# Last stage of an image network: two half-batches in one block, eight in-place slots

## What was changed

Both halves' logits stay resident, and the two blocks become one. Logits arrive in four column chunks, those of the first half from two queues. The eight largest of a row are taken from the eight largest of each chunk. The exponentials are taken twice, once in chunks for their sum (into two slots of x3 that are not yet used) and once in place for the masked product; the mask comes from a bfloat16 copy of the marked logits, chunk by chunk. The experts run with the pooled tokens stationary (four columns) and the weights moving, four experts in four groups of 32 columns. The addition of x3 is done in place in eight slots, loaded five chunks ahead. The second half's experts are placed between the products of chunks 16 to 26 of 56.

```diff
@@ phase_c: sizes, tiles, semaphores @@
-IMG = min(4, B)
+IMG = 4
 R = IMG * EC
-CK = TB if HW // TB % 2 == 0 else TB // 2
+CK = TB
 NK = HW // CK
+NT = B // IMG
+PER = IMG // 2 * NK
+LC = 4
+LW = HW // LC
+SLOT, LEAD = 8, 5
+NQ = EC // 4
+ZEROS, DV = IMG + NT + 2, LC + 1 + 3 + 3 + TOPK - 1
...
-    lt = sb("l", [R, HW])
-    gt = sb("g", [R, HW])
-    w1 = sb("w1", [C + 1, EC, HID])
+    lt = each("l", [R, HW])
+    w1 = sb("w1", [P, EC // 2, HID])
+    w1b = sb("w1b", [EC, HID])
+    chosen = sb("chosen", [R, HW], BF16)
...
+    hid_t = sb("hid_t", [P, NQ, HID])
+    hid = sb("hid", [P, 2 * NQ, 4 * IMG])
+    ot = sb("ot", [P, NQ, C])
...
-    xs = [sb(f"x{i}", [P, CK]) for i in range(2)]
-    ys = [sb(f"y{i}", [P, CK]) for i in range(2)]
+    xs = [sb(f"x{i}", [P, CK]) for i in range(SLOT)]
+    junk = xs[LEAD + 1:]
...
@@ phase_c: the two blocks, one per tile of four images, become one block @@
-    for tile in range(B // IMG):
...
+    def load_logits(eng, t, c, kk):
+        at = (t * IMG // 2 + kk) * HW + c * LW
+        eng.dma_start(lt[t][2 * EC * kk:2 * EC * (kk + 1), c * LW:(c + 1) * LW], logits[:, at:at + LW]).then_inc(l_loaded[t][c], 16)
+    def place_of(n):
+        return n // PER, n // NK, n % NK
...
+        @block.sync
+        def _(sp):
+            def load(n):
+                _, k, c = place_of(n)
+                if n in (LEAD + 1, SLOT - 1):
+                    sp.wait_ge(exp_ready[1], NK)
+                if n >= SLOT:
+                    sp.wait_ge(stored[n % SLOT], 16 * (n // SLOT))
+                sp.dma_start(xs[n % SLOT][:], x3[:, k * HW + c * CK:k * HW + (c + 1) * CK]).then_inc(x_loaded[n % SLOT], 16)
+            def store(n):
+                _, k, c = place_of(n)
+                sp.wait_ge(y_ready, n + 1)
+                sp.dma_start(out_v[k, :, c * CK:(c + 1) * CK], xs[n % SLOT][:]).then_inc(stored[n % SLOT], 16)
+            for c in range(LC):
+                load_logits(sp, 0, c, 0)
...
+            for t in range(1, NT):
+                for c in range(LC):
+                    for kk in range(2):
+                        load_logits(sp, t, c, kk)
+            for n in range(LEAD):
+                load(n)
+            for n in range(NT * PER):
+                if n + LEAD < NT * PER:
+                    load(n + LEAD)
+                store(n)
...
+        @block.scalar
+        def _(act):
+            a = nc.scalar.activation
+            def sums(t, lo, hi):
+                for c in range(lo, hi):
+                    if c > 1:
+                        act.wait_ge(exp_ready[t], c - 1)
+                    a(junk[c % 2][:], lt[t][:, c * CK:(c + 1) * CK], ACT.Exp, bias=neg[t][:],
+                      accum_out=parts[t][:, c:c + 1]).then_inc(exp_ready[t], 1)
+            def gates(t, lo, hi):
+                act.wait_ge(taken[t], 1)
+                for c in range(lo, hi):
+                    part = lt[t][:, c * CK:(c + 1) * CK]
+                    a(part, part, ACT.Exp, bias=neg[t][:]).then_inc(e_ready[t], 1)
+            for c in range(LC):
+                load_logits(act, 0, c, 1)
+            act.wait_ge(zeroed, ZEROS)
+            act.wait_ge(neg_ready[0], 1)
+            sums(0, 0, NK)
+            a(p8[0][:], top[0][:], ACT.Exp, bias=neg[0][:]).then_inc(e8_ready[0], 1)
+            gates(0, 0, 4)
+            pooled(0)
+            gates(0, 4, 9)
+            gelu(0, 0)
+            gelu(0, 1)
+            turned(0)
+            gates(0, 9, NK)
+            act.wait_ge(neg_ready[1], 1)
+            act.wait_ge(exp_ready[0], NK)
+            sums(1, 0, 5)
+            outputs(0)
+            mixer(0)
+            sums(1, 5, NK)
+            a(p8[1][:], top[1][:], ACT.Exp, bias=neg[1][:]).then_inc(e8_ready[1], 1)
+            pooled(1)
+            gates(1, 0, NK)
+            gelu(1, 0)
+            gelu(1, 1)
+            turned(1)
+            outputs(1)
+            mixer(1)
...
+        @block.vector
+        def _(dve):
...
+            def find(t):
+                for c in range(LC):
+                    dve.wait_ge(l_loaded[t][c], 32)
+                    link(t, v.max(some[t][:, TOPK * c:TOPK * (c + 1)], lt[t][:, c * LW:(c + 1) * LW]))
+                link(t, v.max(top[t][:], some[t][:]))
+                v.tensor_scalar(neg[t][:], top[t][:, 0:1], -1.0, None, ALU.mult).then_inc(neg_ready[t], 1)
+                link(t, v.max_index(idx[t][:], top[t][:], lt[t][:]))
+                link(t, v.tensor_copy(idf[t][:], idx[t][:]))
+                link(t, v.tensor_scalar(idf[t][:], idf[t][:], base[:, 0:1], float(t * IMG // 2 * HW), ALU.add, ALU.add))
+                v.tensor_copy(idx[t][:], idf[t][:]).then_inc(idx_ready[t], 1)
+            def take(t):
+                if t:
+                    dve.wait_ge(g_ready[t - 1], NK)
+                v.match_replace(chosen[:], top[t][:], lt[t][:], TAKEN).then_inc(taken[t], 1)
...
+            def gate(t, c):
+                part = slice(c * CK, (c + 1) * CK)
+                dve.wait_ge(taken[t], 1)
+                dve.wait_ge(e_ready[t], c + 1)
+                v.scalar_tensor_tensor(lt[t][:, part], chosen[:, part], 0.99 * TAKEN, lt[t][:, part],
+                                       ALU.is_le, ALU.mult).then_inc(g_ready[t], 1)
+            def pooling(t):
+                dve.wait_ge(exp_ready[t], NK)
+                link(t, v.tensor_reduce(tot[t][:], parts[t][:], AX.X, ALU.add))
+                link(t, v.reciprocal(rec[t][:], tot[t][:]))
+                dve.wait_ge(e8_ready[t], 1)
+                link(t, v.tensor_scalar(q8[t][:], p8[t][:], rec[t][:, 0:1], None, ALU.mult))
+                dve.wait_ge(gathered[t], 16 * TOPK)
+                link(t, v.tensor_scalar(pool_t[t][:, 0, :], rows[:, 0, :], q8[t][:, 0:1], None, ALU.mult))
+                for m in range(1, TOPK - 1):
+                    link(t, v.scalar_tensor_tensor(pool_t[t][:, 0, :], rows[:, m, :], q8[t][:, m:m + 1], pool_t[t][:, 0, :],
+                                                   ALU.mult, ALU.add))
+                m = TOPK - 1
+                for h in (1, 0):
+                    v.scalar_tensor_tensor(pool_t[t][:, h, :], rows[:, m, :], q8[t][:, m:m + 1], pool_t[t][:, 0, :],
+                                           ALU.mult, ALU.add).then_inc(pool_ready[t], 1)
+            find(0)
+            take(0)
+            pooling(0)
+            find(1)
+            for c in range(2):
+                gate(0, c)
+            for n in range(NT * PER):
+                if n < NK - 2:
+                    gate(0, n + 2)
+                if n == NK:
+                    pooling(1)
+                    take(1)
+                if PER - 2 <= n < PER + NK - 2:
+                    gate(1, n - PER + 2)
+                dve.wait_ge(y_prod, n + 1)
+                dve.wait_ge(x_loaded[n % SLOT], 16 * (n // SLOT + 1))
+                v.tensor_tensor(xs[n % SLOT][:], py[n % 2][:, 0:CK], xs[n % SLOT][:], ALU.add).then_inc(y_ready, 1)
...
+        @block.tensor
+        def _(pe):
...
+            def hidden(t, half):
+                pe.wait_ge(px_ready[t], 1)
+                if half:
+                    pe.wait_ge(gelu_ready[t], half)
+                by_expert = pool_x[t][:].rearrange("d (b e) -> d e b", e=EC)
+                for q in range(NQ // 2 * half, NQ // 2 * (half + 1)):
+                    at = q % (NQ // 2) * HID
+                    for g in range(4):
+                        x = 4 * q + g
+                        h = slice(C * half, C * half + C)
+                        dst = ph[32 * g:32 * g + IMG, at:at + HID]
+                        mm(dst, by_expert[h, x, :], w1[h, x % (EC // 2), :], start=True, stop=False)
+                        last = mm(dst, by_e[:, :, x], w1b[:], start=False, stop=True)
+                last.then_inc(h_ready[t], 1)
+            def turn_hidden(t):
+                pe.wait_ge(gelu_ready[t], 2)
+                for n in range(2 * NQ):
+                    last = mm(hid_p[:, 4 * IMG * n:4 * IMG * (n + 1)], hid_t[:, n // 2, P * (n % 2):P * (n % 2) + P], some_of,
+                              start=True, stop=True)
+                last.then_inc(ht_ready[t], 1)
+            def products(t, lo, hi):
+                pe.wait_ge(hid_ready[t], 1)
+                for q in range(lo, hi):
                     for h in range(2):
+                        for g in range(4):
+                            last = mm(po[32 * g:32 * g + IMG, q * C:(q + 1) * C], hid[:, 2 * q + h, IMG * g:IMG * (g + 1)],
+                                      w2[:, 4 * q + g, h, :], start=(h == 0), stop=(h == 1))
+                if hi == NQ:
+                    last.then_inc(o_ready[t], 1)
+            def gather_rows(t):
+                pe.wait_ge(ot_ready[t], 1)
+                for q in range(NQ):
+                    mm(pr, place[:, q, :], ot[:, q, :], start=(q == 0), stop=False)
+                mm(pr, by_e[:].rearrange("e b f -> e (b f)"), bias_e[:], start=False, stop=True).then_inc(pr_ready[t], 1)
+            turn(0)
```

(240 more changed lines are left out.)

65 lines of the change are left out of this document (5 added, 60 removed).

## What the kernel has to compute

```python
def _L1_ffn_ref(x, gate_w, gate_b, weight1, weight2):   # x: 8 images, 12544 tokens, 64 channels; E, H, K = 32, 256, 8
    logits = jnp.einsum('bsd,ed->bse', x, gate_w) + gate_b
    probs = jax.nn.softmax(logits, axis=1)              # over the tokens of an image
    vals, idx = jax.lax.top_k(probs.transpose(0, 2, 1), K)
    ...
    pooled = jnp.einsum('bked,bke->bed', gathered, topv)
    h = jnp.concatenate([pooled.transpose(1, 0, 2), ones], axis=-1)
    h = jax.nn.gelu(jnp.einsum('ebd,edh->ebh', h, weight1), approximate=False)
    h = jnp.concatenate([h, ones], axis=-1)
    out = jnp.einsum('ebh,eho->ebo', h, weight2)
    ...
    weighted = jnp.einsum('beo,bke->bkeo', out, topv).reshape(Bn, K * E, O)
    outputs = outputs.at[jnp.arange(Bn)[:, None], flat_idx].add(weighted)
    return outputs

x = x + _L0_conv_ref(_ln_c(x), ...)
t = _to_tokens(x); t = t + _L0_ffn_ref(_ln_t(t), ...); x = _from_tokens(t, x)
x = x + _L1_conv_ref(_ln_c(x), ...)
t = _to_tokens(x); t = t + _L1_ffn_ref(_ln_t(t), L1_ffn_gate_w, L1_ffn_gate_b, L1_ffn_weight1, L1_ffn_weight2)
x = _from_tokens(t, x)
```

## The kernel as it stood

| of the kernel before | |
|---|---|
| median of three runs | 8588.15 us |
| the profiled execution's own time | 8588.41 us |
| its span in the trace | 8586.6 us |
| first issue of a load of logits in `phase_c`, and the last such issue | 8107.7 and 8347.6 us |
| DMA share of the 16 engines, 8130 to 8160 us | 0.97, 154 GB/s |
| the same, 8160 to 8240 us | 0.19, 30 GB/s |
| VectorE's mask, L1515 (128 x 12544, one per block) | 13.20 us |
| ScalarE's exponentials, L1472 (128 x 12544, one per block) | 10.75 us |
| loads of x3, L1452, each 448 KB | 56, median 4.4 us from issue to landing |

### Its profile

The page is one execution under the profiler, slowest core; times in us unless marked ns, Lnnn a source line. Parts: engine busy times, 40 slices in busy tenths (PEclk is TensorE's granted clock), DMA queues, the critical chain, the costliest instruction groups (busy, mean ns, idle before and its releaser), DMA issues. The chain is left out here.

```text
span 8586.6 us, 102988 instructions
## 1 busy us (share of the span) xinstructions
PE 6282.9 (73%) x30668; PEld 2512.8 (29%) x30668; DVE 6791.2 (79%) x7924; ACT 4293.2 (50%) x5876; POOL 5185.6 (60%) x1723
## 2 busy tenths in 40 slices
PE   6888888888876777676776767777777777777455
PEld 3444444444431222222222222222222222222133
DVE  3555555555547999999999999999999999999634
ACT  1222222222225666666666666666666666666400
POOL 0000000000007999999999999999999999999500
PEclk8889889898977888888888888888888888888666
DMA  1111111111114655656556566565655656565553
GB/s 33 41 42 41 45 39 43 42 40 45 41 36 172 206 196 194 209 184 205 197 195 208 184 202 198 194 211 185 209 192 195 207 190 211 187 202 197 143 154 125
DMA packets 513971, 1253.45 MB, mean 146 GB/s; under 512 B 170085, under 2 KB 172297, under 8 KB 513673
## 3 DMA queue, kind: packets, MB, share of 16 engines
q1 hardware_dynamic: 513417, 1252.41, 45.2%
q0 software_dynamic: 512, 0.53, 0.0%
HBM read 943.30 MB, written 231.21 MB: 137 GB/s over the span
## 5 line engine op out<-in xcount | busy, mean ns | idle before, releaser
L1185 DVE TENSOR_TENSOR_SCAN b_h<-b_a,b_h 128x448 f32<-128x448 f32 x3584 | 3673.9, 1074 | 101.6 <-ACT b_a L1114 95.3
L1023 POOL TENSOR_TENSOR b_h<-b_h,b_ct 128x1792 f32<-128x1792 f32 x896 | 3571.1, 3989 | 279.6 <-DVE b_h L1185 265.8
L1114 ACT ACTIVATE b_a<-b_dts,decay 128x441 f32<-128x441 f32 x3584 | 2225.4, 629 | 1587.2 <-DVE b_h L1185 1560.3
L1035 POOL MEMSET b_seq<- 128x938 f32 x2 | 1.7, 880 | 2496.6 <-POOLq L798 2496.6
L1175 DVE TENSOR_TENSOR b_h<-b_dus,b_b 128x896 f32<-128x896 f32 x1344 | 1434.7, 1068 | 62.0 <-DMA b_dus<-d_dtu 60.6
L1282 PE MATMUL b_b<-b_rows,spread_b 16*128 16x512 f32 (+1 forms) x1792 | 567.6, 652 | 886.4 <-DVE b_h L1175 885.3
L1009 POOL TENSOR_TENSOR b_h<-b_dus,b_bt 128x896 f32<-128x896 f32 x448 | 933.9, 2085 | 44.8 <-DMA b_bt<-d_rows 28.1
L1290 PE MATMUL b_y<-b_h,fold 128*32 128x512 f32 (+1 forms) x7168 | 951.4, 658 | 8.1 <-POOL b_h L1023 8.1
L495 DVE TENSOR_TENSOR a_xg<-a_xd,a_pb 128x784 f32<-128x784 f32 x512 | 495.3, 967 | 519.4 <-PE a_pb L609 517.3
L1251 PE MATMUL b_w<-b_seq,w_conv 128*128 128x384 f32 (+1 forms) x896 | 557.4, 786 | 12.6 <-DMA b_seq<-b_seq 12.6
L1243 PE MATMUL b_w<-b_u,wx 128*64 128x512 f32 x448 | 361.1, 961 | 212.5 <-DVE b_dt L1207 212.5
(11 more groups left out here) (211 smaller groups left out, 8586.9 us busy)
## 6 DMA issues: line engine op xcount, KB each, us to landing
b_bt<-d_rows SPq DMA_DIRECT2D x448, 448.0 KB, 6.0
b_ct<-d_rows SPq DMA_DIRECT2D x448, 448.0 KB, 3.9
b_dts<-d_dt SPq DMA_DIRECT2D x448, 448.0 KB, 5.7
b_dus<-d_dtu SPq DMA_DIRECT2D x448, 448.0 KB, 6.2
a_xd<-a_xn SPq DMA_DIRECT2D x256, 196.0 KB, 3.4
d_dt<-b_dt SPq DMA_DIRECT2D x112, 448.0 KB, 2.5
d_dtu<-b_soft SPq DMA_DIRECT2D x112, 448.0 KB, 2.6
b_seq<-b_seq SPq DMA_DIRECT2D x112, 234.0 KB, 6.4
```

The source lines that it names most:

```text
L1023: nc.gpsimd.tensor_tensor(two, two, ct[t // 4 % 2][:].unsqueeze(1).broadcast_to([P, 2, TB]), ALU.mult).then_inc(hc_done, 2)
L1114: a(steps(bank(aa, k)), steps(half(dts[t % 4], k)), ACT.Exp, scale=decay[:, t % 4, t // 4:t // 4 + 1]).then_inc(a_done, 1)
L1185: v.tensor_tensor_scan(half(hh[t], k), bank(aa, k), half(hh[t], k), 0.0, ALU.mult, ALU.add).then_inc(h_done, 1)
```

## On the chip

Run time went down by 1.6%.

The changed kernel takes 8439.01 us in the median of four runs (8427.82 to 8474.92); the kernel before, timed beside it, takes 8584.35 us. That is 145 us less by the medians. The ratio of the runs is 0.9837, with a 95% interval of 0.9806 to 0.9868, which is 113 to 167 us. The profiled execution took 8443.99 us, and its span is 8442.2 us.

What follows compares the result with a forecast made beforehand. Mostly loads were taken to bound the loop, at 2.75 us a chunk: opening near 8222 us, then 39, 17, 68 and 77 (201 us) and a 5 us store end near 8428. Predicted 8430 us, range 8390 to 8485.

Steps and rivals of the forecast that it cites:

- The second block's load, passes and first layer leave the path: Last stage: the second block's 33.5 us logits load, 13.2 us VectorE passes and experts (first layer 27.5 us) leave the path.
- The loop opens about 114 us after the first load, since the first half's experts fit beside the second half's search: Before the product loop: second half's logits land near 8205 us, first half's experts fit meanwhile by overlapping; loop opens near 8222.
- Chunks 0 to 13 in 39 us and 28 to 55 in 77, with a last store of 5: Product loop without experts: transfers at about 350 GB/s set 2.75 us per chunk, above VectorE's and TensorE's work; then the store.
- VectorE stops for 17 us at chunk 14: Inside the product loop: VectorE leaves the sums for pooling and marking, 17 us.
- Chunks 14 to 27 in 68 us, 36 of them for the second half's experts: Inside the product loop: TensorE carries the second half's experts, 14 times 2.3 us and about 36 more, 68 us.
- Phases one and two keep their work: Ahead of the last stage, which ran from 8107.7 us before: the first two phases' work is unchanged.

## Looking back

### Why the prediction held, and which of its steps did not

The forecast was 8430 us with a range of 8390 to 8485, and 8439.01 us was measured. The time is held; the path to it is not, because errors cancelled. The opening of the stage took 47 us more than forecast. Against that stand 11 us less in the loop and a start of the stage 22 us earlier, which the change does not explain and which is luck.

The main cause of the outcome: x3 is loaded five chunks ahead, and the second half's search, exponentials and experts lie beside the first half's work. With the look-ahead cut to one chunk the last stage was 46 us longer, with the halves put one behind the other 47.5 us, and with both 102 us, of the 122 us by which the change shortened the stage (478.9 to 356.7 us). Against this stands a loss within the change. The experts' first layer runs without overlap, 60.5 us in the first half and 51.2 us in the second. With its products reordered it took 15.6 and 12.2 us, and the stage was another 78 us shorter (278.5 us; 8357.54 us for the kernel). As it stands in the change, the new form of the experts is slower than the old one: from the first matmul of the first layer to the first product of the loop the first half took 56.5 us before (8186.1 to 8242.6 us) and 87.7 us after (8159.2 to 8246.9 us).

Point by point:

- *The second block's load, passes and first layer leave the path.* Right in kind. One logits load and one search are left on the chain of waits ahead of the loop. The first half's pooled tokens were ready 72.7 us after the first load was issued, 67 forecast; the gathered rows landed 8.4 us after VectorE was free for them, while the second half's logits were being loaded.
- *The loop opens about 114 us after the first load, since the first half's experts fit beside the second half's search.* Wrong, by 47 us: it opened after 161.4 us. This is the step that failed: the overlap. The forecast took it from matmuls in the trace before that write 32 columns each (128 records of 755 ns in 19.9 us). Those all use 128 rows. The expert layer alternates 64 rows (a product) with 32 rows (its bias), and a step of 0.94 us held one matmul. When four products ran first and then four biases, such a step held four, and the layer took 15.6 us in the first half instead of 60.5. The loop then opened after 116.2 us. When neighbours never shared a column group but the height still alternated, the layer took 45.6 us, six steps for eight matmuls (6/8 of 60.5 is 45.4). So it is the change of height that blocks. The Trainium skill's page "TensorEngine Tiling (Array Packing)", section "Key Properties", says that a change of the tiling mode, not merely of the tile, drains TensorE. The trace agrees: neighbours of equal height overlapped, and neighbours of 64 and 32 rows did not.
- *Chunks 0 to 13 in 39 us and 28 to 55 in 77, with a last store of 5.* Mis-sized: 30 us, and 62 us with the store. The transfers ran at 398 GB/s in the last stretch, where the forecast took 2.75 us a chunk from 350 GB/s; in the last 12 chunks the pace was 2.2 us. In chunks with a mask it was not the transfers but VectorE that set it, at 2.0 us for a sum and a mask back to back.
- *VectorE stops for 17 us at chunk 14.* Right: 16.4 us from the last sum to the next.
- *Chunks 14 to 27 in 68 us, 36 of them for the second half's experts.* Too short, 87 us were measured, for the same reason as the opening: the sums stood still twice for 27.7 us, behind the two pieces of the first layer.
- *Phases one and two keep their work.* They do, but the stage began 22 us earlier in the profiled execution. The second of the two phases began up to 27 us apart in traces of kernels that share the first, so this part of the difference is not explained by the change.

The sum closes: 8428 forecast as the end of the span, 22 less for the start, 47 more for the opening, 11 less for the loop, gives 8442 us.

What stays open: the earlier start of the stage has no known cause. With the look-ahead and the order of the halves both undone 20 us of the gain were left, and these were not divided further. No run joined the reordered experts with an earlier start of the second half.

### What to carry to other kernels

Before counting on small matmuls to overlap, check that neighbours use the same number of rows as well as different column groups. Here a bias sent as its own matmul of another height broke every run of overlapping products, and grouping by height needed only a new order and gave 78 us. In a loop that loads, adds and stores, count how many chunks ahead the loads are issued: eight slots with a look-ahead of one ran at 3.1 us a chunk, and with five at 2.2 us. Work that is moved between the chunks of such a loop is free only as long as the chunks go on: here the loop stood still for 72 us of it (16.4 and twice 27.7), and the overlap of the halves was worth 47.5 us.

### What the runs showed of the hardware

- Matmuls with four stationary columns overlapped four to one when neighbours had equal height and different column groups (0.96 us for four with 64 rows and 256 moving columns, at the lower clock), and not at all across a change from 64 to 32 rows (0.94 us for one).
- TensorE's clock fell in the second half's expert layer, which it entered at the higher level (2.4 GHz) from the products of full size: the first matmuls of each piece took 0.53 us each, the others 0.94 us, at the lower level (1.2 GHz). The granted clock was 0.62 in each of the two pieces, in which TensorE had no gap (27.00 of 27.00 us busy), and 0.99 in the last 28 chunks (47.47 of 61 us busy). The first half's layer, which TensorE entered from waiting, ran at 0.50 throughout (60.52 of 62 us busy).
- The mask read from bfloat16 was not faster: 1082 ns for a chunk of 896, where the whole-row form with both inputs in float32 took 13.20 us for fourteen times as much (943 ns). The chunks also start an instruction fourteen times as often, and no run parts that from the type.
- Loads and stores of 448 KB from one queue reached 398 GB/s with the DMA engines at 1.01, against 195 GB/s at 0.94 for the whole-row loads of logits into 64 partitions in the kernel before.
